# First 28 neighbour gathers from x, normalised in the ring; three buffers for SyncE's rows; x reload and zeros of the sums on ScalarE's queue

**Profiler page.** One profiled execution on the slowest core, in us unless ns is written; L12 is line 12 of the kernel. 1 busy time (PEld: TensorE's weight loads), 2 busy tenths in 40 slices (PEclk: granted clock), 3 DMA queues, 4 the chain that ended last, 5 costly groups with the idle time before them and its releaser, 6 DMA issues.

```text
span 2276.7 us, 42238 instructions
## 1 busy us (share of the span) xinstructions
PE 1858.7 (82%) x8979; PEld 1546.0 (68%) x8979; DVE 1031.1 (45%) x3863; ACT 1050.7 (46%) x3307; POOL 1601.1 (70%) x1659
## 2 busy tenths in 40 slices
PE   1688888888889777777799999999999999981048
PEld 1678778777888767767757777777777777660037
DVE  7766665566565666664800132231322222131347
ACT  6765666667666766304162333333333333330036
POOL 0777777777777777774577777777777777777370
PEclk7555555665655565555569999999999999995569
DMA  8933333333333333392622122221222222227376
GB/s 271 254 105 104 104 105 107 106 102 105 106 104 106 105 105 104 105 302 84 201 45 48 36 54 43 54 61 43 54 44 53 61 43 54 43 55 245 94 239 210
DMA packets 176660, 242.75 MB, mean 107 GB/s; under 512 B 48554, under 2 KB 133481, under 8 KB 176308
## 3 DMA queue, kind: packets, MB, share of 16 engines
q0 software_dynamic: 64912, 111.38, 20.3%
q1 hardware_dynamic: 99860, 90.86, 12.8%
q10 hardware_dynamic: 11664, 38.28, 4.3%
HBM read 166.83 MB, written 73.54 MB: 106 GB/s over the span
## 4 chain that ended last, share of the span: by engine, by line
POOL 53%; issue 19%; PE 13%; DMA 7%; ACT 3%; DVE 3%; SPq 2%; POOLq 0%; DVEq 0%; ACTq 0%
POOL grow L767 32%; POOL regC L741 19%; PE bank L1790 6%; DMA regC<-x_d,regE 4%; PE bank L1885 2%; PE bank L1727 2%; DMA srt_d<-srt 2%; POOL adst_d L752 2%; SPq L610 2%; ACT regA L802 1%; ACT ol L819 1%; ACT ohf L820 1%; PE bank L1883 1%; PE bank L1695 1%; PE bank L1754 1%
## 5 line engine op out<-in xcount | busy, mean ns | idle before, releaser
L741 POOL DMA_INDIRECT regC<-x_d,regE x771 | 757.2, 982 | 285.1 <-issue 219.1
L767 POOL DMA_INDIRECT grow<-node_d,srt x771 | 741.8, 962 | 235.1 <-issue 234.7
L1790 PE MATMUL bank<-regC 128*128 128x64 f32 x3084 | 661.5, 392 | 153.6 <-DMA regC<-x_d,regE 131.9
L1790 PEld LDWEIGHTS bank<-regC 128*128 128x128 f32 x3084 | 623.1, 301 | 185.7 <-DMA regC<-x_d,regE 154.0
L819 ACT ACTIVATE ol<-iof,sint 128x128 bf16<-128x128 f32 x1024 | 400.4, 391 | 48.2 <-PE bank L1695 48.1
L933 ACT ACTIVATE ol<-bank,b1s 128x256 f32<-128x256 f32 (+1 forms) x400 | 175.9, 472 | 488.4 <-PE bank L1848 457.0
L1847 PE MATMUL bank<-regC,ol 128*128 128x256 f32 x1568 | 385.1, 389 | 15.2 <-ACT ol L933 15.2
L1328 DVE TENSOR_TENSOR regB<-regB,bank 128x128 f32 x782 | 224.9, 288 | 369.5 <-PE bank L1790 347.1
L1837 PE MATMUL bank<-regB,regC 128*128 (+2 forms) x1600 | 377.0, 387 | 11.5 <-ACT ol L933 11.0
L1837 PEld LDWEIGHTS bank<-regB,regC 128*128 128x128 f32 x1600 | 293.8, 192 | 88.1 <-issue 33.7
L1847 PEld LDWEIGHTS bank<-regC,ol 128*128 128x128 f32 x1568 | 290.1, 191 | 90.6 <-issue 54.0
(11 more groups left out here) (343 smaller groups left out, 1549.6 us busy)
## 6 DMA issues: line engine op xcount, KB each, us to landing
grow<-node_d SPq DMA_DIRECT2D x1664, 0.1 KB
y_d<-regA ACTq DMA_DIRECT2D x49, 512.0 KB
grow<-x_d SPq DMA_DIRECT2D x1408, 1.0 KB
x_d<-regA SPq DMA_DIRECT2D x14, 896.0 KB, 4.1
regC<-x_d,regE POOLq DMA_INDIRECT x771, 3.3
grow<-node_d,srt POOLq DMA_INDIRECT x771, 2.4
sums_d<-zero SPq DMA_DIRECT2D x1, 12288.0 KB
sums_d<-regA ACTq DMA_DIRECT2D x32, 384.0 KB, 2.4
```

What stands on the lines that cost most here:

```text
L741: pool.indirect_dma_start(rows[:, i % RS, :], None, x1_d, bass.IndirectOffsetOnAxis(ap=step_src[:, k:k + 1], axis=0)).then_inc(landing(i)[ ...
L767: pool.indirect_dma_start(gslot(h)[:, t, :], None, node_d, bass.IndirectOffsetOnAxis(ap=srcu[:, h * HT + t:h * HT + t + 1], axis=0)).then_ ...
L1790: ins = pe.matmul(slot(k)[:, m * WN:(m + 1) * WN], given[:, m * P:(m + 1) * P], onehot[:, k % OS, :], start=True, stop=True)
```

**Starting point.**

| engine | busy us | share of the span | instructions |
|---|---|---|---|
| TensorE matmul (PE) | 1858.7 | 82% | 8979 |
| TensorE weight load (PEld) | 1546.0 | 68% | 8979 |
| VectorE (DVE) | 1031.1 | 45% | 3863 |
| ScalarE (ACT) | 1050.7 | 46% | 3307 |
| GpSimd (POOL) | 1601.1 | 70% | 1659 |

**Task.**

```python
xn = layernorm(x)
support = xn @ hamilton(weight)                     # 256 x 256 octonion matrix
out = segment_sum(edge_weight[:, None] * support[src], dst, N)
x = x + tanh(batchnorm(out) * gamma + beta)         # graph layer
xn = layernorm(x)                                   # then the expert layer
h = (xn @ W_gat)                                    # 4 heads x 4 experts
# attention over edge_index plus self loops: softmax per destination, weighted sum
scores = layernorm(segment_sum(h[src] * alpha, dst) + b_gat) -> mean of heads -> top 2 of 4, softmax
x = x + sum_e gate_e * (gelu(xn @ W1[e] + b1[e]) @ W2[e] + b2[e])
```

**Patch.** The source indices are transposed and cast before the statistics of x, and GpSimd gathers the rows of the first 28 steps from raw x as soon as they are there. VectorE takes their mean and variance in the ring, and ScalarE normalises them there. The ring has 32 slots instead of 16. Thirteen steps instead of 11 are SyncE's, with three spare buffers in turn. ScalarE's queue issues the reload of x and the zeros of sums_d, these in 8 pieces from step 140 to step 630; SyncE issued both before, the zeros in one piece after its last row. VectorE's preparation of the second graph's edges, which stood ahead of the steps, is spread over steps 4 onward; the sort starts at step 18 instead of 2, the histogram at step 22 instead of 0, with one block in 10 steps instead of 11. The semaphores of the ring and of the later attention gathers trade places.

```diff
     ROWB = -(-GS // P)
     HS = 16
     TURNS = 32
-    RG, RS, OS = 4, 16, 14
+    RG, RS, OS = 4, 32, 14
     RB = RS // RG
+    EARLY = 28
+    EG = EARLY // RG
+    assert EG * RG == EARLY <= RS
...
-    BY_SP = [k for k in range(P // 2, GS) if k % (P // 2) == P // 4]
+    BY_SP = list(range(88, 740, 54))
+    SPARES = 3
     BY_POOL = [k for k in range(GS) if k not in BY_SP]
 
     GP = len(BY_POOL)
     GL = GP // RG - 1
-    assert GP - GL * RG <= 2 * 8
+    PAIRS = 4
+    assert GP - GL * RG <= 2 * PAIRS and BY_POOL[0:EARLY] == list(range(EARLY))
 
     def landing(i):
 
         if i < GL * RG:
             g = i // RG
-            return s_row[g % RB], 16 * (RG * (g // RB) + RG), i % RG == 0
+            return s_grow[g % RB], 16 * (RG * (g // RB) + RG), i % RG == 0
         pair = (i - GL * RG) // 2
-        return s_grow[pair], 16 * min(2, GP - GL * RG - 2 * pair), (i - GL * RG) % 2 == 0
+        return s_row[pair], 16 * min(2, GP - GL * RG - 2 * pair), (i - GL * RG) % 2 == 0
...
+    PAUSE, P0, S0 = 8, 4, 18
...
-    HSTEP = 11
+    HSTEP, H0 = 10, 22
 
     def step_hist(h):
 
-        return HSTEP * (h + 1) + 4
+        return H0 + HSTEP * (h + 1) + 4
 
     COUNTED = step_hist(HB - 1) + 8
...
-        spare = growf[:, FREE + ROWB * P:FREE + ROWB * P + D]
-        assert FREE + ROWB * P + D <= GR * HT * W
+        spare = [growf[:, FREE + ROWB * P + i * D:FREE + ROWB * P + (i + 1) * D] for i in range(SPARES)]
...
+        PIECES = 8
+        zero_steps = {140 + 70 * i: i for i in range(PIECES)}
...
+        def normed(c):
+
+            if c < LOADS:
+                return slice(c * LN, (c + 1) * LN)
+            return slice(NT + (c - LOADS) * RG, NT + (c - LOADS + 1) * RG)
...
             sp.wait_ge(s_x1d, 16 * LOADS)
-            for c in range(LOADS):
-                n0, n1 = c * LN, min((c + 1) * LN, NT - 1)
-                sp.dma_start(xa[:, n0:n1, :], x[n0 * P:n1 * P, :].rearrange("(n p) d -> p n d", p=P)).then_inc(s_xr, 16)
-            sp.dma_start(xa[0:LAST, NT - 1, :], x[(NT - 1) * P:N, :]).then_inc(s_xr, 16)
-
             sp.wait_ge(s_idx, 1)
             at = [sp.alloc_register(f"row{i}") for i in range(HS)]
             for j, k in enumerate(BY_SP):
-                if j:
-                    sp.wait_ge(s_step, BY_SP[j - 1] + 1)
+                if j >= SPARES:
+                    sp.wait_ge(s_step, BY_SP[j - SPARES] + 1)
                 c, p = k // P, k % P
                 for e0 in range(0, P, HS):
                     sp.load(at, row_indices(p)[:, c * P + e0:c * P + e0 + HS])
                     for i in range(HS):
                         node = sp.snap(at[i], min_val=0, max_val=N - 1)
-                        sp.dma_start(spare[e0 + i:e0 + i + 1, :], x1_d[bass.ds(node, 1), :]).then_inc(s_sprow, 16)
-
-            sp.dma_start(sums_d[0:E2, :].rearrange("(p t) w -> p (t w)", p=P).rearrange("p (q z) -> p q z", z=P),
-                         every(zero[:, 0:P], RUN * W // P)).then_inc(s_adz, 16)
+                        sp.dma_start(spare[j % SPARES][e0 + i:e0 + i + 1, :], x1_d[bass.ds(node, 1), :]).then_inc(s_sprow[j % SPARES], 16)
 
...
                                          pattern=[[step, P]], channel_multiplier=1)
             ins.then_inc(s_cst, 1)
 
+            def row_gather(i, table):
+
+                k = BY_POOL[i]
+                pool.indirect_dma_start(rows[:, i % RS, :], None, table,
+                                        bass.IndirectOffsetOnAxis(ap=step_src[:, k:k + 1], axis=0)
+                                        ).then_inc(landing(i)[0], 16)
+
+            pool.wait_ge(s_idx, 1)
+            for i in range(EARLY):
+                row_gather(i, x)
+
             pool.wait_ge(s_uns, 1)
             uns = pool.value_load(unsorted[0:1, 0:1], min_val=0, max_val=1)
             with pool.If(uns > 0):
...
                 with pool.Fori(0, GS) as k:
                     pool.wait_ge(s_uidx, k + 1)
                     pool.sem_inc(s_begun, 1)
-                    pool.indirect_dma_start(rows[:, 0, :], None, x1_d,
+                    pool.indirect_dma_start(urow, None, x1_d,
                                             bass.IndirectOffsetOnAxis(ap=idxr[:, 0, 0:1], axis=0)).then_inc(s_urow, 16)
                 pool.wait_ge(s_uprod, 1 + GS * CB)
 
             pool.wait_ge(s_x1d, 16 * LOADS)
             pool.wait_ge(s_idx, 1)
-            for i, k in enumerate(BY_POOL):
+            for i in range(EARLY, GP):
                 g = i // RG
                 if i % RG == 0 and g >= RB:
                     pool.wait_ge(s_step, BY_POOL[i - RS + RG - 1] + 1)
-                pool.indirect_dma_start(rows[:, i % RS, :], None, x1_d,
-                                        bass.IndirectOffsetOnAxis(ap=step_src[:, k:k + 1], axis=0)
-                                        ).then_inc(landing(i)[0], 16)
+                row_gather(i, x1_d)
 
             pool.wait_ge(s_gnn, 1)
             pool.iota(icol, pattern=[[1, RUN]], base=0, channel_multiplier=0).then_inc(s_icol, 1)
-            pool.wait_ge(s_adz, 16 * 3)
+            pool.wait_ge(s_adz, 16 * (2 + PIECES))
             pool.wait_ge(s_seidx, 1)
             for n in range(NT):
...
             act.wait_ge(s_cstv, 1)
             act.wait_ge(s_zero, 1)
             act.activation(regB[:, :].rearrange("p (q z) -> p q z", z=P), every(zero[:, 0:P], NT * D // P), ACT.Copy).then_inc(s_zacc, 1)
-            for c in range(LOADS + 1):
-                if c < LOADS:
-                    part = slice(c * LN, (c + 1) * LN)
+            for c in range(LOADS + EG + 1):
+                if c < LOADS + EG:
                     act.wait_ge(s_mv1, c + 1)
-                    act.activation(sd1[:, part], mv1[:, part, 1], ACT.Sqrt, bias=eps[:, :], scale=1.0).then_inc(s_sd1, 1)
+                    act.activation(sd1[:, normed(c)], mv1[:, normed(c), 1], ACT.Sqrt, bias=eps[:, :], scale=1.0).then_inc(s_sd1, 1)
                 if c:
                     act.wait_ge(s_rs1, c)
-                    for n in range((c - 1) * LN, c * LN):
-                        ins = act.activation(xa[:, n, :], xa[:, n, :], ACT.Identity, bias=nb1[:, n:n + 1], scale=rs1[:, n:n + 1])
+                    part = normed(c - 1)
+                    for n in range(part.start, part.stop):
+                        row = xa[:, n, :] if n < NT else rows[:, n - NT, :]
+                        ins = act.activation(row, row, ACT.Identity, bias=nb1[:, n:n + 1], scale=rs1[:, n:n + 1])
                     ins.then_inc(s_x1, 1)
 
             act.wait_ge(s_par, 16 * 16)
                     act.activation(ham[r, q // 4, p * S8:(p + 1) * S8], ham4[r, j * S8:(j + 1) * S8], ACT.Copy,
                                    scale=float(SIGN[p][q])).then_inc(s_ham, 1)
 
+            act.wait_ge(s_x1d, 16 * LOADS)
+            for c in range(LOADS):
+                n0, n1 = c * LN, min((c + 1) * LN, NT - 1)
+                act.dma_start(xa[:, n0:n1, :], x[n0 * P:n1 * P, :].rearrange("(n p) d -> p n d", p=P)).then_inc(s_xr, 16)
+            act.dma_start(xa[0:LAST, NT - 1, :], x[(NT - 1) * P:N, :]).then_inc(s_xr, 16)
+
             def histogram(h):
 
...
 
+            def zero_sums(i):
+
+                q = RUN * W // P // PIECES
+                act.dma_start(sums_d[0:E2, :].rearrange("(p t) w -> p (t w)", p=P).rearrange("p (q z) -> p q z", z=P)[:, i * q:(i + 1) * q, :],
+                              every(zero[:, 0:P], q)).then_inc(s_adz, 16)
+
             blocks = {ready(b) + ACT_BLOCK: b for b in woven}
             for k in range(GS):
+                if k in zero_steps:
...
             dve.wait_ge(s_edge, 16 * 9)
             v.mark(dve.tensor_scalar(esf, esi, float(N - 1), 0.0, ALU.min, ALU.max))
             v(dve.tensor_copy(edf, edi))
-            for p in sorted({k % P for k in BY_SP}):
-                v.mark(dve.tensor_copy(row_indices(p), esf[p:p + 1, :, :].rearrange("p c e -> p (c e)")))
+            dve.sem_inc(s_dl, 1)
+            v.mark(dve.tensor_copy(growf[:, FREE:FREE + ROWB * P].bitcast(u32), esf.rearrange("p c e -> p (c e)")))
             v.wait()
             v(dve.tensor_scalar(wv[:, :], pidf[:, :], float(SLOPE), float(-SLACK), ALU.mult, ALU.add))
             v(dve.tensor_tensor(wv[:, :], wv[:, :], edf[:, :, 0], ALU.max))
             v(dve.tensor_scalar(wv[:, :], wv[:, :], 0.0, float(WTOP), ALU.max, ALU.min))
             v(dve.tensor_tensor(edf, edf, each(wv[:, :], P), ALU.subtract))
             dve.sem_inc(s_dl, 1)
+            for b in range(2):
+                dve.wait_ge(s_tr, 1)
+                w = min(4 * P, ROWB * P - b * 4 * P)
+                ins = dve.tensor_copy(step_src[:, b * 4 * P:b * 4 * P + w], bank[1 + b][:, 0:w])
+            ins.then_inc(s_idx, 1)
             v(dve.tensor_scalar(etmp, edf, 0.0, float(WN - 1), ALU.max, ALU.min))
             v(dve.tensor_tensor(etmp, etmp, edf, ALU.is_equal))
...
                 stats(c)
                 if c:
                     norms(c - 1)
+
+            def row_stats(g):
+
```

(136 more changed lines are left out.)

**Predicted.** The prediction took GpSimd's indirect gathers to set the pace where the change acts. It summed 32 us from the gathers and 13 us from the tail to a 45 us gain, so about 2229 us, range 2212 to 2248.

**Outcome.** The edit saved 1.0% of the run time.

The changed kernel takes 2252.16 us (median of 3 runs, 2249.2 to 2254.23), the kernel before 2274.07: ratio 0.9898, 95% interval 0.9884 to 0.9911, 21.9 us less. The time lies 4 us above the predicted range; the forecast was a gain of 45 us. The profiled executions differ by a little more, 2276.7 us of span against 2249.6, which is 27.1 us.

The account below looks back on a forecast made before the run.

Parts of the forecast that it names:

- gathers set the pace, and 28 of them fit in the idle start: GpSimd's neighbour gathers: 28 x 1.285 = 36 us fit before the normalised x is stored; the last ends 34 us earlier.
- I expect to lose about 2 us of it to the ring: Early steps: ScalarE's 28 extra normalisations and 13.5 us reload give TensorE a 28-step backlog, costing about 2 of 34 us.
- the case for a slower kernel: Gather stage: unworked backlog stalls GpSimd on the ring for all 34 us, later sort adds 20: about 2285 us; chance 0.04.
- the 13.3 us of VectorE's wait for the sorted words: Stage's tail: sorted words arrive before VectorE wants them, so its 13.3 us wait vanishes.
- the zeros spread over earlier steps: Stage's tail: without 12 MB of zeros ahead, the sorted words' store takes a few us instead of 34.
- 32 us from the gathers: Gather stage: 34 us from an earlier end of the gathers, less about 2 us lost to the ring.
- 13 from the tail: End of the gather stage: VectorE's 13.3 us wait for the sorted words vanishes, counted as 13 us.

**Why the prediction missed: the gain was 22 us, not 45.**

**The main cause.** The change moved the reload of x (6.4 MB, eight transfers) to ScalarE's queue in one lump ahead of the first histogram block. ScalarE took 20.7 us to issue them and stood still for 19.8 of these, TensorE waited 24.5 us for that block, and GpSimd, whose gathers set the pace, stopped for 16.9 us on a full ring. With the reload alone put back on SyncE the kernel took 0.9832 of the time before, against 0.9898: 15 us less. Left on ScalarE in pieces between histogram blocks, it took 0.9828. The same issuing costs nothing where it is through in time: with no early gathers ScalarE stood for 28.0 us over the eight transfers, but it was through at 98.9 us, TensorE wanted the block at 109.8, and GpSimd waited 0.6 us for TensorE in 50 to 150 us.

**Right: gathers set the pace, and 28 of them fit in the idle start.** They ran from 13.9 us (16 forecast), and the stored rows were there at 55.4 us (58 forecast). With no early gathers the last gather started at 1043.7 us instead of 1030.9.

**Wrong: "I expect to lose about 2 us of it to the ring".** This term failed. GpSimd waited 37.0 us for TensorE, against 15.5 us before, where the forecast added 2. The step named the right pieces (rows to normalise, the reload, a backlog of 28 steps) and sized them wrongly in three ways. First, it took 13.5 us for the reload from the load at the start of the kernel. The reload has its own row in the timeline of before, in the stretch where the transfer engines are full (share 1.10 in 65 to 88 us):

```profile
65.34 26.31 SPq L586 DMA_DIRECT2D regA<-in_x_dram  x7
```

Second, the cost falls on whoever issues: the same 26 us had cost nothing on SyncE, which had no other work. The Trainium skill, "DMA: Bandwidth & Descriptors", section "Issuing engines are not separate DMA queues", says that starting transfers on several engines saves only the sequencer's time to initiate them, "which is usually small relative to the DMA itself". The same section says that all these transfers run on the same 16 DMA engines. What the runs show fits that: their share was 1.02 with ScalarE issuing the reload and 1.11 with SyncE. The "usually small" didn't hold here: the issuing took 20.7 us, nearly as long as the transfers, for the DMA share stayed near 1.1 until 122 us and was 0.10 from 124 us on. The view of 98.5 to 119 us (columns: stretch, its length, PE, PEld, DVE, ACT, POOL, then the granted clock, the DMA share and GB/s):

```profile
98.50:119.00 20.50, 4.67 (x22) 4.48 (x22) 5.34 (x20) 0.88 (x8) 12.85 (x14) 0.50 1.02 327
```

Third, VectorE's work in the first 28 steps was left out of the sum, though the case for a slower kernel named the edge work. VectorE did steps, row statistics and edge words together, and with the reload on SyncE 12 steps took 23 us with VectorE busy for 18.7 of them; GpSimd still waited 9.4 us for TensorE in 50 to 150 us. With three quarters of the row statistics left out as well, that wait fell to 4.0 us and the last gather came 3.9 us earlier. So of the 24 us that the 741 gathers took beyond 1.285 us each, the lump is some 15 and the statistics some 4; the last 5 weren't taken apart.

**Right in size, but not for the reason given alone: the 13.3 us of VectorE's wait for the sorted words.** They vanished, and the prediction gave "the zeros spread over earlier steps" as the reason. With the zeros put back on SyncE in eight transfers the kernel took 0.9908, and the tail was as free as in the changed kernel. SyncE's rows were done by 900.8 us, since three buffers let it run ahead of TensorE, and the zeros were all issued 51 us before the sort ended. So three buffers are enough without the spreading. With one buffer as well the kernel took 1.0016: the row loads began at 1032.1 us, VectorE waited 23.5 us for the words, and the whole gain was gone, with the gathers as early as ever. No run shows the spreading by itself, with one buffer; an estimate says that it would have been enough too, as the rows of the one-buffer run were issued by 978.4 us and its sort ended at 994.6. That the sort starts some 20 us later cost nothing: the last load of the words was issued by 1046.4 us, and VectorE took them up at 1061.1 without a wait.

**The rival was half true.** The forecast's case for a slower kernel, a backlog that stalls GpSimd on the ring, did happen for some 22 us, but not for all 34, as TensorE did 17 steps in 14.8 us (68 matmuls from 88.4 us) once VectorE let it. Nor did the later sort add the 20 us that this case counted.

**The sum.** Forecast: 32 us from the gathers and 13 from the tail. Measured in the profiled runs: 13.5 and 13.6. With the reload on SyncE the last gather starts 28.7 us earlier than before (1044.4 to 1015.7), and the gain is 38 us in all.

**What to carry to other kernels.**

A transfer that is moved to another engine's queue brings its issuing time with it: take that time from the row of the same transfer in the same stretch, not from a quieter one, and set it against what that engine has to deliver next. When transfer queues are full, issue in pieces between blocks of work (0.4 us each here against 3.1). When a pace-setting engine gets a head start, look for which of the others now does the extra work, since a ring only lends the slack that the slowest of them can pay back; and when a queue in order holds a small urgent transfer behind a large one, ask what lets the engine reach the large one sooner, buffers or place, and test each by itself.

**What was not expected of the hardware.**

- Issuing one transfer of 0.9 MB from ScalarE took 0.374 to 0.442 us when they were some 9 us apart (DMA share 0.66 in 100 to 165 us), and 0.442 to 4.447 us when seven came in a row beside the gathers, with the share at 1.02. From the third of them on ScalarE did no other work until all were issued.
- The 12 MB of zeros took 0.60 us to issue as one transfer, and the next, the store of 0.5 MB, then took 34.2 us to issue. As eight transfers in a row they took 40.7 us themselves and left 6.04 us or 0.35 us to the store behind them, by whether it followed at once. In sum that is 34.8 us against 46.7 us or 41.1 us: most of the waiting stays, at another instruction.
